# Radix select in a Macaron block on one Trainium2 core: the digit from PSUM in one step, ACT's raw sum

## The chip, the cores and the metric

One core of a Trainium2 chip runs the whole program in one launch. The metric is the device time of a run in microseconds; the median of several runs is given, and one more execution is taken by the hardware profiler. The engines are PE (matmul), DVE (vector), ACT (scalar), POOL (GpSimd) and SP, which issues DMAs.

## What is computed

A Macaron block over 2,048 tokens (4 x 512) of width 128: a half-weighted mixture of experts, a scan in the place of attention, and the same mixture again, each added to the residual. The part that matters here is expert choice, where each of 8 experts picks its 256 most probable tokens:

```python
probs = jax.nn.softmax(logits, axis=-1)
gates, idx = jax.lax.top_k(probs.T, cap)      # cap = 2048 // 8 = 256
xe = xn[idx]
...
out = jnp.zeros((T, h), x.dtype).at[flat_idx].add(weighted)
gate_sums = jnp.zeros((T, 1), x.dtype).at[flat_idx].add(gates.reshape(-1, 1))
out = out / jnp.maximum(gate_sums, 1e-09)
```

## The kernel before

Every engine has its own program, written out by hand, and engines meet only through semaphores. `Chain.link` lets an engine wait for its own last instruction before the next one that reads its result; `Chain.mark` counts an instruction without waiting.

An FFN layer (`ffn_act`, `ffn_dve`, `ffn_pe` with k = 0 and 1) normalises the tokens, computes router logits and softmax, and writes rows of tokens and probabilities to DRAM. Then it needs, for each expert, the 256th largest probability. The kernel finds it by a radix search over the bits of the float, which for positive floats order as integers do. The 128 partitions are 8 experts times 16 candidates. `quad`, four banks of PSUM, holds on each of an expert's 16 partitions the same 2,048 probabilities. In round d (`DIGITS` = 7 rounds, `SHIFTS` = 26, 22, ..., 2) partition g of an expert tests the prefix found so far with the digit g put in at bit `SHIFTS[d]`:

- DVE makes `cand` (integers, L725 and L731) and `cand_neg` (L708), the same times -2^60.
- DVE counts in `compared` (L710) how many of the first 1,024 tokens reach the candidate, into `passing`. ACT passes over the other 1,024 with Sign (L519) and sums the signs: tokens above less tokens below, in `sign_sum`. An operation with such a sum shows as two rows, the pass and an accumulator read. A lowest bit set beforehand keeps these tokens off the candidates, so there are no zeros among the signs.
- ACT turns its sum into `needed` (L522): how many of DVE's tokens the candidate needs to get 256 in all.
- DVE compares (L720): `enough` is 1 where `passing` is at least `needed`.
- PE multiplies by `same_bf`, the block matrix that adds over an expert's 16 partitions (L1000). The count of candidates with enough, less one, is the digit.
- DVE takes the count less one as an integer (`digit`, L728), shifts it and ORs it into the next candidate (L731). `prefix` follows in the next round, beside the passes (L715).

After seven rounds the last two bits are found by three candidates on a smaller table (L734 to L745), then DVE and PE rank the picked tokens (L748 to L774), and token numbers `token_i` (L793) release POOL, which gathers the rows (L434), two indirect DMAs an expert. PE, ACT and DVE compute each expert's layers, and POOL scatters and adds the outputs (L446). SP reads the sums back, and DVE adds them to `xres` (L833).

The order on each engine around the change: ACT waits for the last transposes (`cand_ps`, L516), runs the rounds, and then copies `prob_t` (L525). DVE starts the first pass as soon as its half of `quad` is there. PE runs one matmul a round and nothing else. The constants `cf` come by SP's queue early on; the cast of the block matrix is L866. The bank that takes the count is `bank[1]` in every round.

Of the kernel before, what the change touches and what calls it, by code (L numbers as in the profile page):

```python
# [21 lines left out]
P = 128  # L22
# [34 lines left out]
for _name, _width in (("ident", P), ("below", P), ("same", P), ("tile_of", TILES), ("slot", CAP), ("part", CT),  # L57
                      ("half", CT), ("parity", 2), ("third", 3), ("right", 1), ("base", 2)):
    CF[_name] = (sum(w for _, w in CF.values()), _width)
# [3 lines left out]
def constant_tables():  # L63
# [15 lines left out]
    f[:, at["base"]] = (g * P)[:, None] * f[:, at["parity"]]  # L79
    i = np.zeros((P, 2 * DIGITS + 1 + LOW), np.int32)  # L80
# [25 lines left out]
def build(nc, x, attn_w, attn_b, freq_w, freq_b, out_w, out_b, proj_w, proj_b, identity,  # L106
          norm_w, router_wt, router_b, blob, fc2_b, const_f, const_i, out):
    ctx = ExitStack()
    with ctx:
# [19 lines left out]
        def const(name):  # L129
# [28 lines left out]
        needed = sb("needed", [P, 1])  # L158
# [104 lines left out]
            "cand_neg": "DVE: candidates for ACT to compare with",  # L263
            "needed": "ACT: how many of DVE's tokens a candidate needs",
# [203 lines left out]
        def _(act):  # L468
# [9 lines left out]
            def ffn_act(k):  # L478
# [38 lines left out]
                for d in range(DIGITS):  # L517
                    act.wait_ge(f["cand_neg"], d + 1)
                    chain.link(nc.scalar.activation(  # L519
                        signs[:, :], quad[:, :, :].rearrange("p a b -> p (a b)")[:, own_tiles * P:TOKENS], ACT.Sign,  # L520
                        bias=cand_neg[:, 0:1], scale=SIGN_SCALE, accum_out=sign_sum[:, :]))
                    nc.scalar.activation(needed[:, :], sign_sum[:, :], ACT.Copy, scale=-0.5,  # L522
                                         bias=float(CAP - SIGN_TILES * P / 2)).then_inc(f["needed"], 1)
# [93 lines left out]
        def _(dve):  # L617
# [78 lines left out]
            def ffn_dve(k):  # L696
# [5 lines left out]
                link(nc.vector.memset(prefix[:, :], 0))  # L702
                dve.wait_ge(f["cand_ps"], own_tiles // TPB)

                link(nc.vector.tensor_tensor(cand[:, :], prefix[:, :], ci[:, 0:1], ALU.bitwise_or))
                for d in range(DIGITS):

                    nc.vector.tensor_scalar(cand_neg[:, :], cand[:, :].bitcast(F32), -SIGN_SCALE, None, ALU.mult)\  # L708
                        .then_inc(f["cand_neg"], 1)
                    chain.mark(nc.vector.tensor_scalar(  # L710
                        compared[:, :], quad[:, :, :].rearrange("p a b -> p (a b)")[:, 0:own_tiles * P],
                        cand[:, :].bitcast(F32), None, ALU.is_ge, ALU.add, accum_out=passing[:, :]))
                    if d:

                        chain.mark(nc.vector.scalar_tensor_tensor(  # L715
                            prefix[:, :], digit[:, :], ci[:, DIGITS + d - 1:DIGITS + d], prefix[:, :],
                            ALU.logical_shift_left, ALU.bitwise_or))
                    chain.wait()
                    dve.wait_ge(f["needed"], d + 1)
                    nc.vector.tensor_scalar(enough[:, :], passing[:, :], needed[:, :], None, ALU.is_ge)\  # L720
                        .then_inc(f["enough"], 1)
                    last = d == DIGITS - 1
                    if not last:

                        link(nc.vector.tensor_tensor(cand[:, :], prefix[:, :], ci[:, d + 1:d + 2], ALU.bitwise_or))  # L725

                    dve.wait_ge(f["digit_ps"], d + 1)
                    link(nc.vector.tensor_scalar(digit[:, :], bank[1][:, 0:1], -1.0, 0.0, ALU.add, ALU.max))  # L728
                    shift = ci[:, DIGITS + d:DIGITS + d + 1]
                    found = prefix if last else cand  # L730
                    link(nc.vector.scalar_tensor_tensor(found[:, :], digit[:, :], shift, found[:, :],  # L731
                                                        ALU.logical_shift_left, ALU.bitwise_or))
# [133 lines left out]
            nc.vector.tensor_copy(same_bf[:, :], const("same")).then_inc(s_setup, 1)  # L866
# [351 lines left out]
```

## Time and profile before

| what | us |
|---|---|
| median of 3 runs | 360.43 (359.63 to 360.61) |
| the profiled execution, its own time | 358.79 |
| its span in the profile | 357.0 |

| engine | busy us | share |
|---|---|---|
| PE | 224.7 | 63% |
| DVE | 215.4 | 60% |
| ACT | 163.7 | 46% |
| POOL | 98.6 | 28% |

Times in rows are microseconds from the span's start unless marked ns. A row of the timeline has the start, the length, the engine, the line of the program, the operation, what it writes and reads with shapes, and in brackets how long the engine sat idle before and who released it. No engine is near full over the whole span: the stages have different limits, so the shares of busy time say little and the stage has to be read by itself. In windows, PEclk is the TensorE clock that was granted, as a share of full speed.

### The profile page before, as it was taken

The page shows a single profiled execution, that of the slowest core. Times are in us where ns is not written, and L with a number is a line of the kernel's source. Part 1 is how long each engine was busy: PE and PEld are TensorE (multiplying, and loading weights), DVE is VectorE, ACT ScalarE, POOL GpSimd, SP SyncE. Part 2 cuts the span into 40 slices and gives each one's busy share as a digit, 9 for nine tenths or more (in the row PEclk, how much of TensorE's full clock was granted, in tenths as well). Part 3 has the DMA queues.
Part 4 walks back from the last instruction along what each step waited for, and adds up shares of the span by engine and source line. Part 5 has one row for each costly group of instructions (what it writes and reads, how often), then busy time and mean ns, then how long its engine had stood idle before and what let it go on. Part 6 is the DMA issues. An engine that isn't in the chain of part 4 may idle for free.

```text
span 357.0 us, 5471 instructions
## 1 busy us (share of the span) xinstructions
PE 224.7 (63%) x1760; PEld 172.1 (48%) x1760; DVE 215.4 (60%) x786; ACT 163.7 (46%) x367; POOL 98.6 (28%) x91
## 2 busy tenths in 40 slices
PE   0960033999400789999999999986820219997000
PEld 0860032899300436666666666655710207997000
DVE  5747774234217917888888888899457761333053
ACT  2644412444200487887778887724544133342000
POOL 2245006778852000000000000000000047788802
PEclk9999999999855599999999999996555556999555
DMA  6999201234456000000000000000210002244484
GB/s 188 360 310 400 87 3 39 57 45 37 38 88 176 1 2 0 2 2 2 2 0 2 2 2 0 2 3 0 76 50 0 1 23 57 47 39 37 36 221 141
DMA packets 26663, 22.97 MB, mean 64 GB/s; under 512 B 3088, under 2 KB 24336, under 8 KB 26128
## 3 DMA queue, kind: packets, MB, share of 16 engines
q1 hardware_dynamic: 20432, 14.14, 12.8%
q0 software_dynamic: 6208, 8.52, 12.4%
q8 instruction: 14, 0.23, 0.3%
q14 instruction: 9, 0.07, 0.1%
HBM read 13.09 MB, written 9.57 MB: 63 GB/s over the span
## 4 chain that ended last, share of the span: by engine, by line
PE 37%; POOL 19%; DVE 18%; issue 11%; ACT 7%; DMA 5%; SPq 0%; DVEq 0%; POOLq 0%
POOL acc L446 11%; POOL taken L434 8%; PE quad L1089 6%; PE bank L1145 5%; PE quad L1128 5%; PE pair L1128 5%; ACT signs L519 4%; PE quad L1092 4%; PE pair L971 3%; PE bank L961 2%; DMA acc<-y_gated,token_i 2%; DMA acc_sb<-acc 2%; DVE stats L624 2%; DVE xres L833 2%; PE pair L1113 2%
## 5 line engine op out<-in xcount | busy, mean ns | idle before, releaser
L434 POOL DMA_INDIRECT taken<-rows,token_i x32 | 30.6, 957 | 205.9 <-DVE token_i L793 196.7
L446 POOL DMA_INDIRECT acc<-y_gated,token_i x32 | 50.0, 1562 | 9.8 <-issue 9.8
L543 ACT ACTIVATE hidden<-quad,weights 128x256 f32<-128x256 f32 x64 | 26.8, 470 | 42.9 <-PE quad L1041 42.6
L1041 PE MATMUL quad<-taken_t,weights 128*128 128x256 f32 x128 | 35.2, 424 | 1.6 <-DVE taken_t L804 1.6
L961 PE MATMUL bank<-cf,normed 128*128 128x128 f32 x48 | 11.0, 400 | 39.4 <-DVE normed L655 39.3
L833 DVE SCALAR_TENSOR_TENSOR xres<-acc_sb,gate_sum,xres 128x128 f32<-128x128 f32 x48 | 14.5, 367 | 29.1 <-DMA acc_sb<-acc 26.6
L1055 PEld LDWEIGHTS pair<-weights,hidden 128*128 128x128 f32 x256 | 30.8, 192 | 0.7
L1055 PE MATMUL pair<-weights,hidden 128*128 128x128 f32 x256 | 30.8, 275 | 0.0
L812 DVE TENSOR_TENSOR y_sum<-pair,fc_bias 128x256 f32<-128x256 f32 x16 | 6.8, 424 | 38.2 <-PE pair L1055 38.2
L1041 PEld LDWEIGHTS quad<-taken_t,weights 128*128 128x128 f32 x128 | 26.0, 214 | 6.7 <-DVE taken_t L804 3.2
L474 ACT ACTIVATE normed<-xres,shift_by,newton 128x128 f32<-128x128 f32 x24 | 9.9, 482 | 40.7 <-DVE shift_by L648 40.7
L961 PEld LDWEIGHTS bank<-cf,normed 128*128 128x128 f32 x48 | 8.4, 205 | 41.2 <-DVE normed L655 31.4
L883 DVE SCALAR_TENSOR_TENSOR frac<-turns,phase 128x256 f32<-128x256 f32 x36 | 15.3, 425 | 17.6 <-ACT turns L559 17.2
L556 ACT ACTIVATE phase<-quad,freq_col 128x256 f32<-128x256 f32 x36 | 17.0, 473 | 17.7 <-PE quad L1092 17.7
L519 ACT ACTIVATE signs<-quad,cand_neg 128x1024 bf16<-128x1024 f32 x14 | 15.6, 1113 | 19.0 <-DVE cand_neg L708 15.9
L1000 PE MATMUL bank<-enough,same_bf 128*128 128x1 bf16 x14 | 2.6, 184 | 34.2 <-DVE enough L720 34.2
L1145 PE MATMUL bank<-cf,q_tok 128*128 128x128 f32 x144 | 23.6, 287 | 0.0
L1089 PE MATMUL quad<-q,freq_sb 128*64 128x256 f32 x144 | 23.5, 404 | 0.0
L587 ACT ACTIVATE q<-bank 128x512 f32<-128x512 f32 x36 | 20.9, 580 | 4.3 <-PE bank L1145 4.3
L1092 PE MATMUL quad<-q,freq_sb 128*64 128x256 f32 x144 | 21.7, 379 | 0.0
L1128 PE MATMUL quad<-out_w_sb,waves 64*128 64x128 f32 x288 | 20.9, 285 | 1.0 <-ACT waves L594 1.0
L1128 PEld LDWEIGHTS quad<-out_w_sb,waves 64*128 64x128 f32 x288 | 17.5, 187 | 8.0 <-ACT waves L594 8.0
(153 smaller groups left out, 475.8 us busy)
## 6 DMA issues: line engine op xcount, KB each, us to landing
weights<-in_blob SPq DMA_DIRECT2D x8, 514.0 KB, 8.6
acc<-acc_sb POOLq DMA_DIRECT2D x4, 1024.0 KB, 8.1
acc_sb<-acc SPq DMA_DIRECT2D x16, 256.0 KB, 3.9
rows<-normed SPq DMA_DIRECT2D x4, 544.0 KB, 3.9
xres<-in_x SPq DMA_DIRECT2D x4, 256.0 KB, 3.6
out<-xres SPq DMA_DIRECT2D x4, 256.0 KB, 3.1
fc_bias<-in_fc_b SPq DMA_DIRECT2D x1, 512.0 KB, 6.0
taken<-rows,token_i POOLq DMA_INDIRECT x32, 2.6
```

Source lines behind the costliest of these rows:

```text
L434: nc.gpsimd.indirect_dma_start(out=taken[:, e, c, :], out_offset=None, in_=rows_dram[k], in_offset=bass.IndirectOffsetOnAxis(ap=token_i[:, ...
L446: nc.gpsimd.indirect_dma_start(out=acc_dram[k][e % 2], out_offset=bass.IndirectOffsetOnAxis(ap=token_i[:, n:n + 1], axis=0), in_=y_gated[: ...
L519: chain.link(nc.scalar.activation(signs[:, :], quad[:, :, :].rearrange("p a b -> p (a b)")[:, own_tiles * P:TOKENS], ACT.Sign, bias=cand_n ...
L543: ins = nc.scalar.activation(hidden[:, e % 2, ft, :], quad[:, 2 * (e % 2) + half, t * CAP:(t + 1) * CAP], ACT.Gelu, bias=weights[:, e, FF ...
L833: ins = nc.vector.scalar_tensor_tensor(xres[:, g, :], acc_sb[:, par, g, :], gate_sum[:, g:g + 1], xres[:, g, :], ALU.mult, ALU.add)
L961: ins = nc.tensor.transpose(bank[b % 2][:, t * P:(t + 1) * P], normed[:, b * TPB + t, 0:C], ident)
L1041: ins = nc.tensor.matmul(quad[:, 2 * (e % 2) + ft // 2, (ft % 2) * CAP:(ft % 2 + 1) * CAP], weights[:, e, ft * P:(ft + 1) * P], taken_t[:, ...
L1055: ins = nc.tensor.matmul(bank[2 + e % 2][:, c * P:(c + 1) * P], hidden[:, e % 2, ft, c * P:(c + 1) * P], weights[:, e, FF + ft * C:FF + (f ...
L1089: nc.tensor.matmul(quad[half * NF:(half + 1) * NF, b % 2, 0:HALF], freq_sb[:, 1, :], q[:, b, PAD + half * HALF:PAD + (half + 1) * HALF], s ...
L1092: ins = nc.tensor.matmul(quad[half * NF:(half + 1) * NF, b % 2, 0:HALF], freq_sb[:, 0, :], q[:, b, PAD + half * HALF - shift:PAD + (half + ...
L1128: nc.tensor.matmul(z_ps[:, half, t * P:(t + 1) * P], waves[rows, b % 2, wave, t * P:(t + 1) * P], out_w_sb[rows, wave, :], start=t == 0 an ...
L1145: ins = nc.tensor.transpose(bank[b % 2][:, t * P:(t + 1) * P], q_tok[:, b % 2, t, :], ident)
```

## The change

The reduction over an expert's candidates leaves out the first one (digit 0, which always has enough), so that the count is the digit itself with no "less one": the rows of `same_bf` for g = 0 are multiplied by the new constant `later`, which is 0 there. The prefix found so far is kept as a float, `found`, and the next candidates are one operation from PSUM: count times 2^shift plus `cand_from`, where `cand_from` is `found` plus the constant `step` (g times 2^shift) of the next round. The last two digits, whose bits don't fit a float's mantissa, go through integers. The count alternates between `bank[1]` and `bank[3]`. ACT computes `cand_neg` for itself from `cand`, and hands over the raw `sign_sum`; DVE adds the constant to its own count (`passing_more`) and compares.

```diff
-                      ("half", CT), ("parity", 2), ("third", 3), ("right", 1), ("base", 2)):
+                      ("half", CT), ("parity", 2), ("third", 3), ("right", 1), ("base", 2), ("step", 7), ("later", 1)):
...
+    f[:, at["step"]] = g[:, None] * 2.0 ** np.array(SHIFTS)[None]
+    f[:, at["later"]] = (g > 0)[:, None]
...
                 for d in range(DIGITS):
-                    act.wait_ge(f["cand_neg"], d + 1)
-                    chain.link(nc.scalar.activation(
+                    act.wait_ge(f["cand"], d + 1)
+                    chain.link(nc.scalar.activation(cand_neg[:, :], cand[:, :].bitcast(F32), ACT.Copy,
+                                                    scale=-SIGN_SCALE))
+                    nc.scalar.activation(
                         signs[:, :], quad[:, :, :].rearrange("p a b -> p (a b)")[:, own_tiles * P:TOKENS], ACT.Sign,
-                        bias=cand_neg[:, 0:1], scale=SIGN_SCALE, accum_out=sign_sum[:, :]))
-                    nc.scalar.activation(needed[:, :], sign_sum[:, :], ACT.Copy, scale=-0.5,
-                                         bias=float(CAP - SIGN_TILES * P / 2)).then_inc(f["needed"], 1)
+                        bias=cand_neg[:, 0:1], scale=SIGN_SCALE, accum_out=sign_sum[:, :]).then_inc(f["signed"], 1)
...
-                link(nc.vector.memset(prefix[:, :], 0))
+                chain.mark(nc.vector.memset(found[:, :], 0.0))
+                nc.vector.tensor_copy(cand[:, :], ci[:, 0:1]).then_inc(f["cand"], 1)
                 dve.wait_ge(f["cand_ps"], own_tiles // TPB)
-
-                link(nc.vector.tensor_tensor(cand[:, :], prefix[:, :], ci[:, 0:1], ALU.bitwise_or))
                 for d in range(DIGITS):
 
-                    nc.vector.tensor_scalar(cand_neg[:, :], cand[:, :].bitcast(F32), -SIGN_SCALE, None, ALU.mult)\
-                        .then_inc(f["cand_neg"], 1)
-                    chain.mark(nc.vector.tensor_scalar(
+                    dve.wait_ge(f["cand"], d + 1)
+                    link(nc.vector.tensor_scalar(
                         compared[:, :], quad[:, :, :].rearrange("p a b -> p (a b)")[:, 0:own_tiles * P],
                         cand[:, :].bitcast(F32), None, ALU.is_ge, ALU.add, accum_out=passing[:, :]))
+                    link(nc.vector.tensor_scalar(passing_more[:, :], passing[:, :],
+                                                 float(SIGN_TILES * P / 2 - CAP), None, ALU.add))
+                    dve.wait_ge(f["signed"], d + 1)
+                    nc.vector.scalar_tensor_tensor(enough[:, :], sign_sum[:, :], -0.5, passing_more[:, :],
+                                                   ALU.mult, ALU.is_le).then_inc(f["enough"], 1)
+
                     if d:
-
-                        chain.mark(nc.vector.scalar_tensor_tensor(
-                            prefix[:, :], digit[:, :], ci[:, DIGITS + d - 1:DIGITS + d], prefix[:, :],
+                        link(nc.vector.scalar_tensor_tensor(
+                            found[:, :], bank[3 - 2 * (d % 2)][:, 0:1], float(2 ** SHIFTS[d - 1]),
+                            found[:, :], ALU.mult, ALU.add))
+                    if d < DIGITS - 2:
+                        link(nc.vector.tensor_tensor(cand_from[:, :], found[:, :], const("step")[:, d + 1:d + 2],
+                                                     ALU.add))
+                    dve.wait_ge(f["digit_ps"], d + 1)
+                    count = bank[1 + 2 * (d % 2)][:, 0:1]
+                    if d < DIGITS - 2:
+                        nc.vector.scalar_tensor_tensor(cand[:, :], count, float(2 ** SHIFTS[d]), cand_from[:, :],
+                                                       ALU.mult, ALU.add).then_inc(f["cand"], 1)
+                    elif d < DIGITS - 1:
+                        link(nc.vector.scalar_tensor_tensor(prefix[:, :], count, float(2 ** SHIFTS[d]), found[:, :],
+                                                            ALU.mult, ALU.add))
+                        nc.vector.tensor_tensor(cand[:, :], prefix[:, :], ci[:, d + 1:d + 2], ALU.bitwise_or)\
+                            .then_inc(f["cand"], 1)
+                    else:
+                        link(nc.vector.tensor_copy(digit[:, :], count))
+                        link(nc.vector.scalar_tensor_tensor(
+                            prefix[:, :], digit[:, :], ci[:, DIGITS + d:DIGITS + d + 1], prefix[:, :],
                             ALU.logical_shift_left, ALU.bitwise_or))
-                    chain.wait()
-                    dve.wait_ge(f["needed"], d + 1)
-                    nc.vector.tensor_scalar(enough[:, :], passing[:, :], needed[:, :], None, ALU.is_ge)\
-                        .then_inc(f["enough"], 1)
...
-                    dve.wait_ge(f["digit_ps"], d + 1)
-                    link(nc.vector.tensor_scalar(digit[:, :], bank[1][:, 0:1], -1.0, 0.0, ALU.add, ALU.max))
...
-            nc.vector.tensor_copy(same_bf[:, :], const("same")).then_inc(s_setup, 1)
+            nc.vector.tensor_scalar(same_bf[:, :], const("same"), const("later"), None, ALU.mult).then_inc(s_setup, 1)
...
-                    nc.tensor.matmul(bank[1][:, 0:1], same_bf[:, :], enough[:, :], start=True, stop=True)\
+                    nc.tensor.matmul(bank[1 + 2 * (d % 2)][:, 0:1], same_bf[:, :], enough[:, :], start=True, stop=True)\
```

## Rows read from the trace of the kernel before

**Rows 1.** The page's chain that ended last: shares of the span by line
```profile
POOL acc L446 11%; POOL taken L434 8%; PE quad L1089 6%; PE bank L1145 5%; PE quad L1128 5%; PE pair L1128 5%; ACT signs L519 4%; PE quad L1092 4%; PE pair L971 3%; PE bank L961 2%; DMA acc<-y_gated,token_i 2%; DMA acc_sb<-acc 2%; DVE stats L624 2%; DVE xres L833 2%; PE pair L1113 2%
```

**Rows 2.** Windows, us: length, each engine busy (instructions), PEclk, DMA share, GB/s; six rounds of each search
```profile
26.41:43.06 16.65, 1.09 (x6) 0.62 (x6) 13.36 (x49) 8.55 (x19) 5.08 (x7) 1.00 0.67 264
...
262.02:278.51 16.49, 1.11 (x6) 0.62 (x6) 12.86 (x49) 8.55 (x19) 0.00 (x0) 0.50 0.00 0
```

**Rows 3.** Timeline, round 1 of the second search: start us, us, engine, line
```profile
263.04 0.15 DVE L708 TENSOR_SCALAR cand_neg<-cand 128x1 f32<-128x1 f32 x1
263.11 1.27 DVE L710 TENSOR_SCALAR_CACHE_REDUCE compared<-quad,cand 128x1024 bf16<-128x1024 f32 x1
263.23 1.11 ACT L519 ACTIVATE signs<-quad,cand_neg 128x1024 bf16<-128x1024 f32 x1 [1.31 <-DVE cand_neg L708]
264.24 0.19 ACT L519 ACTIVATION_READ_ACCUMULATOR signs<-quad,cand_neg 128x1 f32 x1
264.31 0.08 DVE L710 DVE_READ_ACCUMULATOR compared<-quad,cand 128x1 f32 x1
...
264.46 0.20 ACT L522 ACTIVATE needed<-sign_sum 128x1 f32<-128x1 f32 x1
264.77 0.22 DVE L720 TENSOR_SCALAR enough<-passing,needed 128x1 bf16<-128x1 f32 x1 [0.25 <-ACT needed L522]
264.90 0.15 DVE L725 TENSOR_TENSOR cand<-prefix,ci 128x1 int32<-128x1 int32 x1
...
265.05 0.18 PE L1000 MATMUL bank<-enough,same_bf 128*128 128x1 bf16 x1 [2.56 <-DVE enough L720]
265.34 0.16 DVE L728 TENSOR_SCALAR digit<-bank 128x1 int32<-128x1 f32 x1 [0.29 <-PE bank L1000]
265.53 0.22 DVE L731 SCALAR_TENSOR_TENSOR cand<-digit,ci,cand 128x1 int32<-128x1 int32 x1
265.78 0.15 DVE L708 TENSOR_SCALAR cand_neg<-cand 128x1 f32<-128x1 f32 x1
```

**Rows 4.** Groups of DVE: a scalar_tensor_tensor with an immediate scalar, eight columns
```profile
L642 DVE SCALAR_TENSOR_TENSOR newton<-newton 128x8 f32<-128x8 f32 x6 | 1.0, 167 | 0.2
```

**Rows 5.** Timeline, end of round 2 of the first search
```profile
31.52 0.52 DVE L715 SCALAR_TENSOR_TENSOR prefix<-digit,ci,prefix 128x1 int32<-128x1 int32 x1
...
32.07 0.22 DVE L720 TENSOR_SCALAR enough<-passing,needed 128x1 bf16<-128x1 f32 x1
```

**Rows 6.** Timeline, round 0 of the second search
```profile
260.48 1.11 ACT L519 ACTIVATE signs<-quad,cand_neg 128x1024 bf16<-128x1024 f32 x1 [1.54 <-PE quad L988]
...
262.02 0.22 DVE L720 TENSOR_SCALAR enough<-passing,needed 128x1 bf16<-128x1 f32 x1 [2.48 <-ACT needed L522]
```

**Rows 7.** Timeline, round 6 of the second search and what follows it
```profile
278.51 0.22 DVE L720 TENSOR_SCALAR enough<-passing,needed 128x1 bf16<-128x1 f32 x1 [0.25 <-ACT needed L522]
...
279.00 0.16 DVE L728 TENSOR_SCALAR digit<-bank 128x1 int32<-128x1 f32 x1 [0.28 <-PE bank L1000]
...
279.45 0.16 DVE L734 TENSOR_TENSOR cand_low<-prefix,ci 128x3 int32<-128x3 int32 x1
```

**Rows 8.** Timeline, set-up: constants landed, first transposes, bf16 block matrix, first exponentials
```profile
8.95 2.39 POOL L425 DMA_DIRECT2D acc<-acc_sb  x4 [6.28 <-DMA router_bias<-in_router_b]
...
9.21 1.94 PE L961 MATMUL bank<-cf,normed 128*128 128x128 f32 x8 [9.21 <-DVE normed L655]
...
14.58 0.21 DVE L866 CAST same_bf<-cf 128x128 bf16<-128x128 f32 x1
...
17.19 0.25 ACT L501 ACTIVATE expd<-logits 128x64 f32<-128x64 f32 x1
```

**Rows 9.** Windows: gathers to last scatter of either layer, and the attention scan between
```profile
54.53:102.60 48.07, 33.44 (x208) 30.15 (x208) 13.53 (x52) 15.46 (x34) 38.63 (x31) 0.93 0.32 43
...
134.00:230.50 96.50, 96.40 (x1038) 65.39 (x1038) 80.77 (x206) 75.78 (x173) 0.00 (x0) 1.00 0.01 1
...
289.95:338.25 48.30, 33.55 (x208) 30.16 (x208) 13.30 (x52) 14.21 (x33) 38.85 (x31) 0.82 0.33 43
```

More of the change, by code:

```diff
@@ L157, in build @@
         sign_sum = sb("sign_sum", [P, 1])
-        needed = sb("needed", [P, 1])
+        passing_more = sb("passing_more", [P, 1])
+        found = sb("found", [P, 1])
+        cand_from = sb("cand_from", [P, 1])
         cand_low = sb("cand_low", [P, LOW], I32)
@@ L262, in build @@
             "prob_t": "ACT: the same in SBUF",
-            "cand_neg": "DVE: candidates for ACT to compare with",
-            "needed": "ACT: how many of DVE's tokens a candidate needs",
+            "cand": "DVE: a round's candidates",
+            "signed": "ACT: its tokens above a candidate less those below",
             "enough": "DVE: whether enough tokens reach a candidate",
@@ L719, in ffn_dve @@
-                    dve.wait_ge(f["needed"], d + 1)
-                    nc.vector.tensor_scalar(enough[:, :], passing[:, :], needed[:, :], None, ALU.is_ge)\
-                        .then_inc(f["enough"], 1)
-                    last = d == DIGITS - 1
-                    if not last:
-                        link(nc.vector.tensor_tensor(cand[:, :], prefix[:, :], ci[:, d + 1:d + 2], ALU.bitwise_or))
-                    dve.wait_ge(f["digit_ps"], d + 1)
-                    link(nc.vector.tensor_scalar(digit[:, :], bank[1][:, 0:1], -1.0, 0.0, ALU.add, ALU.max))
@@ L729, in ffn_dve @@
[L729 to L732, printed above, removed]
+                    link(nc.vector.tensor_scalar(passing_more[:, :], passing[:, :],
+                                                 float(SIGN_TILES * P / 2 - CAP), None, ALU.add))
```

## The prediction

> **What bounds the kernel now.** I read the page's chain first, for what ends last: `signs`, ACT's pass over its half of the tokens in each round of the radix search, has 4% of the span there [rows 1]. Then the windows, for the search as a stretch: from the first `enough` (the verdict on a round's candidates) to the last, six rounds take 16.65 us in the first layer and 16.49 in the second, 2.75 us a round [rows 2]. PE is busy for 1.1 us of each, and in the second the granted clock is 0.50 of full speed with the rounds no longer: PE's speed does not set this stage. Then the timeline of one round, for who waits for whom [rows 3]. It is one closed ring with no slack. Start to start, in us: `cand_neg` to `signs` 0.19; `signs` to its accumulator read 1.01; that to `needed` 0.22; to `enough` 0.31; to the matmul 0.28; to `digit` 0.29; to `cand` 0.19; to the next `cand_neg` 0.25. The sum is 2.74. DVE's own pass, `compared`, starts earlier and its read-out begins 1.20 later, at 264.31, so it waits for ACT. Whatever leaves this ring leaves it six times a search; only `signs` itself cannot shrink.
>
> A second thing to see is the price of a hand-off. Where an engine waits once, the next operation begins 0.03 or 0.04 after the last one's end. Where DVE first waits for itself and then for another engine, the gap is 0.11: `needed` ends 264.66, `enough` begins 264.77; the matmul ends 265.23, `digit` begins 265.34 [rows 3]. When its own wait passes last, the gap is 0.03 again: a slow `prefix` ends 32.04, `enough` begins 32.07 [rows 5].
>
> **The change, part by part.** The new ring is `cand` (DVE), its negation (ACT), `signs`, accumulator read, `enough`, matmul, `cand`.
>
> *`digit` goes.* Minus 0.19. The candidate is made by one scalar_tensor_tensor from PSUM with immediate scalars. The trace has none of that shape. Below, nothing on DVE that computes is cheaper than the 0.15 of a one-column tensor_scalar; above stands the 0.22 of the present integer form, whose scalar is a column [rows 3]. With an immediate scalar and eight columns it is 0.167 [rows 4], the same instruction, so I take 0.16 and keep 0.15 to 0.22. With 0.04 of hand-off ACT starts at 0.20. Reading PSUM seems to cost nothing: `digit` from PSUM takes 0.16, `cand_neg` from SBUF 0.15 [rows 3]. The Trainium skill, "VectorE: DVE Perf Modes", in its section on the TRN2 errata, gives PSUM sources about twice the fixed cycles of SBUF ones; by its figures that would be an estimated 0.06 us on each new PSUM-reading operation. No term here uses that; what a dearer operation does is a rival below.
>
> *Negation goes to ACT.* The nearest row is `needed`, a one-column ACT Copy with immediates: 0.20 [rows 3]; with 0.03 of hand-off on ACT itself, 0.23. On DVE it was 0.15 and 0.04, so this leg is 0.04 dearer. Bounds 0.19 and 0.31 (0.20 with the dear gap). I take 0.23, as the new wait is a single one. The Trainium skill, "ScalarE: Activation LUTs", Rules for kernel authors, says to multiply on VectorE rather than ScalarE; by the rows that would be the 0.04 back, some 0.5 us over both searches, less what it holds up `compared`.
>
> *`needed` goes.* Its 0.22 before and 0.31 after become the read's 0.19 plus 0.11 of a double wait: 0.30 instead of 0.53, bounds 0.22 and 0.30. Its arithmetic becomes `passing_more` on DVE and a factor in `enough`.
>
> *`enough`* becomes an operation with an immediate: 0.16, again 0.15 to 0.22. The matmul began 0.06 after its end, so 0.22 instead of 0.28. The matmul to `cand` stays 0.29, a double wait as before.
>
> Sum of the ring: 0.20 + 0.23 + 1.01 + 0.30 + 0.22 + 0.29 = 2.25, so 0.50 less a round.
>
> *What moved beside the ring, and its cover.* DVE from `cand`: `compared` at 0.20, its read at 1.40, `passing_more` at 1.52, done with its own wait at 1.71. ACT allows `enough` at 0.20 + 0.23 + 1.01 + 0.30 = 1.74. The cover is 0.03 thin. After `enough` DVE updates `found` and makes `cand_from`; `cand` queues behind them. `found` begins 0.07 after `enough` starts (L725 began 0.13 after a 0.22 operation [rows 3]), then 0.20 and 0.19: ready at 0.46, against 0.22 + 0.29 = 0.51 from PE. Two alternating banks let `found` read the last count while PE writes the next. Without cover each hundredth shows in each round.
>
> *The exceptions.* Round 0: ACT's negation now queues behind its wait for the transposes, so `signs` begins 0.23 after 260.48; it meets `enough` at 260.48 + 0.23 + 1.01 + 0.30 = 262.02, where it stood [rows 6]. Gain nil. The step from round 5 to 6 makes the integer prefix first and then an OR, one operation of 0.20 more: 2.45, a gain of 0.30. After the last `enough`, `cand_low` followed at 0.94, with a single wait before `digit` (0.49 after `enough`) [rows 7]. Now `found` stands ahead of it and makes that wait double: 0.22 + 0.29 + 0.19 + 0.25 = 0.95. Gain minus 0.01.
>
> *Set-up.* Eight more columns on 668 of constants, about 1% of one early load: the last constant had landed by 8.95 and PE's start at 9.21 was released by DVE, not by it [rows 8]. The masked block matrix takes perhaps 0.07 longer than its cast at 14.58, beneath exponentials that start at 17.19 [rows 8]. Both nothing; uncovered they would cost under 0.1 each.
>
> A search gains 5 x 0.50 + 0.30 - 0.01 = 2.79, two gain 5.6. What follows is a serial chain to the first gather, and then GpSimd's gathers and scatters at their own pace: 48.07 and 48.30 us at a granted clock of 0.93 and 0.82 [rows 9]. They begin when token numbers come, so the gain passes whole. The profiled execution took 358.79 (span 357.0), hence 353.2. It lies 1.6 under the median of 360.43; from the median: **354.8**.
>
> **Rivals.**
> *The new operations are dear* (0.09). If they cost 0.22 like the integer form, `cand` and `enough` each lose 0.06: a round gains 0.38, the odd step 0.18, the end loses 0.07; two searches gain 4.0: 356.4. For it: only the present form of that operation reads 0.22. Against: [rows 4]. The errata rule named above leads the same way.
> *DVE ends last* (0.08). If `passing_more` and the wait after it meet the 0.11 gap instead of 0.03, DVE is ready at 1.87, not 1.71, so 0.13 is lost in each of twelve rounds, 1.6: 356.4. For it: the thin cover. Against: two own waits in a row show 0.03.
> *The gain is absorbed* (0.03). The rewrite is worth nothing if the gathers wait for something other than the search; then 360.4. Against: the chain runs through every round.
> *Slower, by the clock in the attention scan* (0.04). PE is busy for 96.4 of 96.5 us there at 1.00 [rows 9]. Should the shift leave part of it at the low level, PE-bound work takes twice as long, so each us of the scan's stretch at that level costs 0.5. From 11 us on it eats the 5.6; at 16 us the time is 360.43 - 5.6 + 8 = 362.8. For it: the clock does drop elsewhere. Against: what PE does just before the scan is unchanged, only earlier.
>
> **The numbers.** The forecast itself has 0.76. Its low bound: if both double waits show 0.03, DVE's legs decide, 1.71 for 1.74 and 0.46 for 0.51, 0.08 a round, 1.0 in all: 353.8; half of the runs' spread of 1 us takes that to 353.3. The high end holds both rivals at 356.4 and the same half-spread, rounded up: 357.2. About 0.3% (1.1 us) is what a measurement here can tell. Faster 0.93, same 0.03, slower 0.04.
>
> **What would show it.** In the changed profile: rounds of 2.25; `enough` 0.16 long; `signs` 0.43 after `cand`; `enough` 0.30 after ACT's read; `cand` 0.29 after the matmul; six rounds in 13.7 us; no change in round 0; the gathers 2.8 and 5.6 us earlier. Wrong if `enough` follows DVE's `passing_more`, if `cand` follows `cand_from`, or if the scan's clock leaves 1.00.

## The result, and the profile of the changed kernel

The changed kernel takes 355.39 us in the median of 4 runs (354.75 to 356.41), the kernel before 360.39. The ratio is 0.9862 with a 95% interval of 0.9835 to 0.9889: 5.0 us faster, where 5.6 were forecast. Timed again beside the experiments it is 0.9852 (0.9836 to 0.9867), 5.1 us. The profiled execution took 354.75 us with a span of 352.7, so 4.0 and 4.3 under the profiled execution before.

First the ring, in the timeline of the changed kernel's second search (`cand` of round 0 to `cand` of round 1). These rows answer to [rows 3].

```profile
260.41 0.16 DVE L731 SCALAR_TENSOR_TENSOR cand<-bank,cand_from 128x1 int32<-128x1 f32 x1 [0.28 <-PE bank L1010]
260.60 0.20 ACT L523 ACTIVATE cand_neg<-cand 128x1 f32<-128x1 f32 x1 [0.80 <-DVE cand L731]
260.60 1.28 DVE L712 TENSOR_SCALAR_CACHE_REDUCE compared<-quad,cand 128x1024 bf16<-128x1024 f32 x1
260.84 1.11 ACT L525 ACTIVATE signs<-quad,cand_neg 128x1024 bf16<-128x1024 f32 x1
261.81 0.08 DVE L712 DVE_READ_ACCUMULATOR compared<-quad,cand 128x1 f32 x1
261.85 0.19 ACT L525 ACTIVATION_READ_ACCUMULATOR signs<-quad,cand_neg 128x1 f32 x1
261.93 0.15 DVE L715 TENSOR_SCALAR passing_more<-passing 128x1 f32<-128x1 f32 x1
262.14 0.16 DVE L718 SCALAR_TENSOR_TENSOR enough<-sign_sum,passing_more 128x1 bf16<-128x1 f32 x1
...
262.36 0.19 PE L1010 MATMUL pair<-enough,same_bf 128*128 128x1 bf16 x1 [2.06 <-DVE enough L718]
262.41 0.16 DVE L726 TENSOR_TENSOR cand_from<-found,cf 128x1 f32<-128x1 f32 x1
262.66 0.16 DVE L731 SCALAR_TENSOR_TENSOR cand<-pair,cand_from 128x1 int32<-128x1 f32 x1
```

From `cand` to `cand` it is 2.25 us, against 2.75. Start to start, each hand-off reads: ACT starts 0.19 after `cand`; `signs` 0.24 after the negation; the accumulator read 1.01 later; `enough`, now 0.16 long, 0.29 after that; the matmul 0.22 later; `cand` 0.30 after it. Beside it runs DVE's own line: `passing_more` starts at 261.93. An operation of this size and its wait take 0.19, so DVE could have let `enough` go at 262.12. It goes at 262.14.

Round 0 and the end of the second search answer to [rows 6] and [rows 7]. ACT's first `signs` starts 0.23 after the negation, and `enough` 1.54 after ACT's first step, as before; `cand_low` is 0.96 behind the last `enough`, before 0.94.

```profile
258.36 0.20 ACT L523 ACTIVATE cand_neg<-cand 128x1 f32<-128x1 f32 x1 [1.54 <-PE quad L998]
258.59 1.11 ACT L525 ACTIVATE signs<-quad,cand_neg 128x1024 bf16<-128x1024 f32 x1
...
259.90 0.16 DVE L718 SCALAR_TENSOR_TENSOR enough<-sign_sum,passing_more 128x1 bf16<-128x1 f32 x1 [2.40 <-ACT signs L525]
```

```profile
273.57 0.16 DVE L718 SCALAR_TENSOR_TENSOR enough<-sign_sum,passing_more 128x1 bf16<-128x1 f32 x1
...
274.53 0.16 DVE L744 TENSOR_TENSOR cand_low<-prefix,ci 128x3 int32<-128x3 int32 x1
```

The windows, cut at the first and last `enough` of each search and from the first gather to the last scatter, answer to [rows 2] and [rows 9]. The columns are as there.

```profile
26.41:40.66 14.25, 1.09 (x6) 0.62 (x6) 12.36 (x41) 8.55 (x19) 5.01 (x7) 1.00 0.78 305
52.15:100.30 48.15, 33.03 (x208) 29.82 (x208) 13.22 (x52) 15.46 (x34) 38.71 (x32) 0.92 0.32 43
133.00:229.00 96.00, 95.51 (x1026) 64.41 (x1020) 81.20 (x207) 75.61 (x172) 0.00 (x0) 1.00 0.01 1
259.90:273.57 13.67, 1.11 (x6) 0.62 (x6) 11.80 (x41) 8.54 (x19) 0.00 (x0) 0.50 0.00 0
285.02:333.28 48.26, 32.84 (x208) 29.73 (x208) 13.22 (x52) 14.21 (x33) 38.81 (x32) 0.82 0.32 43
```

The second search fell from 16.49 to 13.67, the first only from 16.65 to 14.25. GpSimd's stretch is unchanged, 48.15 and 48.26 us against 48.07 and 48.30. The gathers begin 2.38 and 4.93 us earlier, where 2.8 and 5.6 were forecast. The difference of the spans adds up, taken from the starts in the two timelines: -2.40 in the first search, -2.82 in the second, +0.06 from the searches to the last scatters of both layers, +0.19 from the last scatter of the first layer to the first `enough` of the second, and +0.67 from the last scatter to the end (18.75 us before, 19.42 now). That makes -4.3.

Why the first search gained less is in its timeline. Its steps are 2.53, 2.25, 2.54, 2.24, 2.25 and 2.44.

```profile
26.11 0.67 POOL L410 TENSOR_TENSOR rest<-rest,parts 128x256 f32<-128x256 f32 x1
...
26.41 0.38 DVE L718 SCALAR_TENSOR_TENSOR enough<-sign_sum,passing_more 128x1 bf16<-128x1 f32 x1 [2.38 <-ACT signs L525]
...
31.19 0.75 POOL L416 TENSOR_TENSOR bias<-pick 128x256 bf16<-128x256 f32 x1
31.27 0.15 DVE L722 SCALAR_TENSOR_TENSOR found<-pair,found 128x1 f32<-128x1 f32 x1
...
31.46 0.50 DVE L726 TENSOR_TENSOR cand_from<-found,cf 128x1 f32<-128x1 f32 x1
31.99 0.16 DVE L731 SCALAR_TENSOR_TENSOR cand<-bank,cand_from 128x1 int32<-128x1 f32 x1
```

`enough` takes 0.38 instead of 0.16 and ends at 26.79, when GpSimd's two-input operation ends (26.78). `cand_from` takes 0.50 and ends at 31.96, again with GpSimd's (31.94). Both read two tiles in SBUF. `found`, which reads one of its two inputs from PSUM, took its usual 0.15 beneath the same GpSimd operation. The slow `prefix` of [rows 5], with two tiles in SBUF, was the same thing: it ended at 32.04, and a GpSimd operation at 32.01.

The same stretch of the kernel before, at the first `enough`:

```profile
26.21 0.67 POOL L406 TENSOR_TENSOR rest<-rest,parts 128x256 f32<-128x256 f32 x1
26.41 0.22 DVE L720 TENSOR_SCALAR enough<-passing,needed 128x1 bf16<-128x1 f32 x1 [2.48 <-ACT needed L522]
26.54 0.35 DVE L725 TENSOR_TENSOR cand<-prefix,ci 128x1 int32<-128x1 int32 x1
```

The old `enough`, one tile and a scalar column, took its usual 0.22 beneath GpSimd's operation. The `cand` behind it was held (0.35 instead of 0.15), but it stood off the ring, as PE's count was not yet there. So the change did two things at once: it took the slack away, and it gave `enough`, which is on the ring, a form that can be held.

The chain that ended last, by line, has `compared` now, where `signs` stood in [rows 1]:

```profile
POOL acc L450 8%; PE quad L1051 7%; PE quad L1099 6%; PE bank L1155 5%; PE quad L1138 5%; PE pair L1138 5%; PE pair L1065 5%; DVE compared L712 4%; PE quad L1102 4%; PE pair L981 3%; DVE stats L628 2%; DVE xres L843 2%; DMA acc<-y_gated,token_i 2%; DMA acc_sb<-acc 2%; PE bank L971 2%
```

That reads as if DVE's pass had become the limit. The experiments say otherwise.

### The profile page after: what moved, and what is told of

Its sections match the earlier page's. It is cut to its first block, busy times and chain, and to the rows that moved or that the text cites. A ratio compares the mean times of both kernels' runs of the same rounds, so it can differ in the third digit from the quotient of the medians.

```text
span 352.7 us, 5461 instructions
## 1 busy us (share of the span) xinstructions
PE 223.0 (63%) x1760; PEld 171.1 (49%) x1760; DVE 213.2 (60%) x774; ACT 163.8 (46%) x367; POOL 98.7 (28%) x91
## 3 DMA queue, kind: packets, MB, share of 16 engines
q1 hardware_dynamic: 20432, 14.15, 12.9%
## 4 chain that ended last, share of the span: by engine, by line
PE 48%; DVE 25%; POOL 9%; issue 7%; DMA 7%; ACT 3%; SPq 0%; DVEq 0%; POOLq 0%
POOL acc L450 8%; PE quad L1051 7%; PE quad L1099 6%; PE bank L1155 5%; PE quad L1138 5%; PE pair L1138 5%; PE pair L1065 5%; DVE compared L712 4%; PE quad L1102 4%; PE pair L981 3%; DVE stats L628 2%; DVE xres L843 2%; DMA acc<-y_gated,token_i 2%; DMA acc_sb<-acc 2%; PE bank L971 2%
## 5 line engine op out<-in xcount | busy, mean ns | idle before, releaser
L1051 PE MATMUL quad<-taken_t,weights 128*128 128x256 f32 x128 | 34.3, 416 | 1.8 <-DVE taken_t L814 1.8
L843 DVE SCALAR_TENSOR_TENSOR xres<-acc_sb,gate_sum,xres 128x128 f32<-128x128 f32 x48 | 15.6, 388 | 30.8 <-DMA acc_sb<-acc 27.9
L1138 PE MATMUL pair<-out_w_sb,waves 64*128 64x128 f32 x288 | 20.9, 285 | 0.6 <-ACT waves L598 0.6
L1138 PEld LDWEIGHTS pair<-out_w_sb,waves 64*128 64x128 f32 x288 | 17.5, 187 | 7.3 <-ACT waves L598 7.3
```

The lines of the kernel that those rows point to most:

```text
L843: ins = nc.vector.scalar_tensor_tensor(xres[:, g, :], acc_sb[:, par, g, :], gate_sum[:, g:g + 1], xres[:, g, :], ALU.mult, ALU.add)
L1051: ins = nc.tensor.matmul(quad[:, 2 * (e % 2) + ft // 2, (ft % 2) * CAP:(ft % 2 + 1) * CAP], weights[:, e, ft * P:(ft + 1) * P], taken_t[:, ...
L1138: nc.tensor.matmul(z_ps[:, half, t * P:(t + 1) * P], waves[rows, b % 2, wave, t * P:(t + 1) * P], out_w_sb[rows, wave, :], start=t == 0 an ...
```

## The experiments

The same measures of every run's own profile, in us (steps are from `enough` to `enough`; the usual step is that of rounds 1 to 4):

| kernel | median | ratio to before (95%) | usual step | six rounds, first / second search | last scatter to end |
|---|---|---|---|---|---|
| before | 359.9 | 1 | 2.75 | 16.65 / 16.49 | 18.75 |
| changed, first profile | 355.39 | 0.9862 (0.9835 to 0.9889) | 2.25 | 14.25 / 13.67 | 19.42 |
| e0_after_again | 354.81 | 0.9852 (0.9836 to 0.9867) | 2.25 | 14.42 / 13.68 | 19.59 |
| e1_raw_only | 359.11 | 0.9976 (0.9965 to 0.9988) | 2.67 | 16.77 / 16.02 | 19.29 |
| e2_digit_only | 357.86 | 0.9931 (0.9905 to 0.9958) | 2.49 | 15.70 / 15.14 | 19.65 |
| e3_negate_dve | 354.72 | 0.9855 (0.9837 to 0.9872) | 2.28 | 14.62 / 14.16 | 19.16 |
| e4_dve_more | 357.12 | 0.9926 (0.9901 to 0.9951) | 2.41 | 15.25 / 14.91 | 18.75 |
| e5_init | 355.44 | 0.9870 (0.9841 to 0.9899) | 2.25 | 14.17 / 13.68 | 20.31 |
| e6_join | 353.59 | 0.9839 (0.9795 to 0.9883) | 2.17 | 14.00 / 13.17 | 19.71 |
| e7_join_init | 354.07 | 0.9833 (0.9807 to 0.9858) | 2.12 | 14.00 / 12.89 | 20.62 |
| e8_pool_late | 355.80 | 0.9879 (0.9855 to 0.9903) | 2.25 | 13.74 / 13.67 | 19.41 |
| e9_all | 352.59 | 0.9796 (0.9769 to 0.9823) | 2.12 | 12.95 / 12.88 | 19.64 |
| e11_control | 352.69 | 0.9796 (0.9771 to 0.9820) | 2.12 | 13.40 / 12.89 | 19.61 |
| e10_bias_dve | 353.28 | 0.9799 (0.9778 to 0.9819) | 2.12 | 12.95 / 12.88 | 19.86 |

The ratios are to runs of the kernel before on the same chip as the experiment; its median there was 359.7 to 360.2. The last column is the reason to read an effect of a few tenths in the steps and not in the total: the DMAs and sums after the last scatter take 18.75 to 20.62 us from one profile to the next, and that of the kernel before is among the shortest.

**The changed kernel again.** 

> The changed kernel once more, timed in five rounds. Theory (the ring of waits was shortened by 0.50 us a round): about 5.0 to 5.6 us under the kernel before, ratio 0.984 to 0.987, and rounds of 2.25 us in the second search. In the first search two rounds are longer, 2.5 us, as in the first profile of it, where an operation of DVE with two SBUF inputs meets a two-input operation of GpSimd. Rival (that was chance): the first search also takes 13.7 us for its six rounds.

Measured: 0.9852, steps of 2.25 and 13.68 in the second search, and again two long steps in the first, 2.71 and 2.54. It was not chance.

**Only the raw sum**, on the kernel before:

```diff
-                    chain.link(nc.scalar.activation(
-                        signs[:, :], ...
-                    nc.scalar.activation(needed[:, :], sign_sum[:, :], ACT.Copy, ...
+                    nc.scalar.activation(
+                        signs[:, :], ... accum_out=sign_sum[:, :]).then_inc(f["needed"], 1)
...
+                    link(nc.vector.tensor_scalar(passing_more[:, :], passing[:, :], ..., None, ALU.add))
+                    nc.vector.scalar_tensor_tensor(enough[:, :], sign_sum[:, :], -0.5, passing_more[:, :],
```

> The kernel before with one edit: ACT hands over its raw sum, and DVE makes passing_more. Theory (a round ends with whichever side is last): DVE's own line is compared, prefix, passing_more, ready 0.07 + 1.20 + 0.25 + 0.19 = 1.71 us after cand_neg, where enough stood at 1.73; so the round loses only 0.02 there and 0.06 by the shorter enough: rounds of 2.66 to 2.67, and 1.4 to 1.6 us in all, ratio 0.996. Rival (each edit is worth its own term): rounds of 2.45, 4.1 us in all, ratio 0.989.

Measured: steps of 2.67 in all rounds of the second search. Its timeline, round 2:

```profile
266.63 0.19 ACT L519 ACTIVATION_READ_ACCUMULATOR signs<-quad,cand_neg 128x1 f32 x1
266.70 0.08 DVE L708 DVE_READ_ACCUMULATOR compared<-quad,cand 128x1 f32 x1
266.70 0.22 DVE L713 SCALAR_TENSOR_TENSOR prefix<-digit,ci,prefix 128x1 int32<-128x1 int32 x1
266.95 0.15 DVE L717 TENSOR_SCALAR passing_more<-passing 128x1 f32<-128x1 f32 x1
267.14 0.16 DVE L720 SCALAR_TENSOR_TENSOR enough<-sign_sum,passing_more 128x1 bf16<-128x1 f32 x1
```

ACT's read ends at 266.82, but `enough` starts at 267.14, right behind `passing_more`, which queued behind `prefix`. ACT's 0.23 saved are worth 0.02, and the shorter `enough` 0.06. In total 0.8 us, less than expected: the first search gained nothing, with two steps of 3.01 and 3.08. In that search GpSimd held `cand` once (0.65 instead of 0.15) and `prefix` twice (0.30 and 0.62 instead of 0.22). So the edits are not additive: the raw sum is worth 0.08 a round alone, but 0.21 on top of the other edit (e2_digit_only and e3_negate_dve below, steps of 2.49 and 2.28), which takes `prefix` from between `compared` and `enough`.

**Only the digit.** The changed kernel with `cand_neg` on DVE and `needed` on ACT again (counted on the semaphores `cand` and `signed`):

```diff
-                    act.wait_ge(f["cand"], d + 1)
-                    chain.link(nc.scalar.activation(cand_neg[:, :], cand[:, :].bitcast(F32), ACT.Copy, ...
+                    act.wait_ge(f["cand"], 2 * (d + 1))
...
+                    nc.scalar.activation(needed[:, :], sign_sum[:, :], ACT.Copy, ...
...
-                    link(nc.vector.tensor_scalar(passing_more[:, :], passing[:, :], ...
+                    nc.vector.tensor_scalar(cand_neg[:, :], cand[:, :].bitcast(F32), -SIGN_SCALE, None, ALU.mult)
-                    nc.vector.scalar_tensor_tensor(enough[:, :], sign_sum[:, :], -0.5, passing_more[:, :],
+                    nc.vector.tensor_scalar(enough[:, :], passing[:, :], needed[:, :], None, ALU.is_ge)
```

> The changed kernel with ACT's part as before: cand_neg on DVE, needed on ACT, so that only the masked count and the candidate from PSUM are new. Theory: the digit's 0.19 goes and the candidate is 0.05 cheaper, so rounds of 2.50, the integer step 2.70, 0.07 lost at the end: 2.3 us in all, ratio 0.9935. Rival (found and cand_from now stand ahead of cand and eat the gain): rounds of 2.6 or more, ratio 0.997 or higher.

Measured: 2.49, the integer step 2.69, ratio 0.9931. The masked count and the candidate from PSUM bring 0.26 a round, with `found` and `cand_from` covered.

**The negation back on DVE**, ahead of `compared`, the rest as changed; the edit is the first hunk above and the line that makes `cand_neg`.

> The changed kernel with the negation back on DVE, ahead of compared. Theory (DVE has no cover): ACT's leg is 0.04 shorter, but compared starts 0.07 later and DVE is ready at 1.78 us after cand instead of 1.71, so enough follows DVE and the round is 2.30 instead of 2.25; round 0 gains 0.23, because ACT no longer negates between the transposes and signs. Level with the changed kernel within 0.3 us. Rival (multiplying is cheaper on DVE, and ACT's leg ends last): rounds of 2.21, and 1 us under the changed kernel.

Measured: steps of 2.28, not 2.30 and far from 2.21, and a median 0.1 from the changed kernel's. `enough` followed `passing_more` by 0.19. A round is 0.03 longer; round 0 is 0.24 shorter (`enough` 1.34 after the last transpose, before 1.58). So here it is no matter which engine multiplies.

**DVE one operation longer:**

```diff
-                                                 float(SIGN_TILES * P / 2 - CAP), None, ALU.add))
+                                                 float(SIGN_TILES * P / 2 - CAP) - 1.0, None, ALU.add))
+                    link(nc.vector.tensor_scalar(passing_more[:, :], passing_more[:, :], 1.0, None, ALU.add))
```

> The changed kernel with one more one-column operation of DVE, and its wait, between passing_more and enough (0.19 to 0.21 us). It measures DVE's cover. Theory (ACT allows enough last, DVE is ready 0.02 to 0.03 before): the round grows by 0.17, to 2.42, about 2 us in all. Rival 1 (DVE already ends last): by the whole 0.20, to 2.45. Rival 2 (there is ample cover): no change.

```profile
265.14 0.19 ACT L525 ACTIVATION_READ_ACCUMULATOR signs<-quad,cand_neg 128x1 f32 x1
265.22 0.15 DVE L715 TENSOR_SCALAR passing_more<-passing 128x1 f32<-128x1 f32 x1
265.41 0.15 DVE L717 TENSOR_SCALAR passing_more<-passing_more 128x1 f32<-128x1 f32 x1
265.60 0.16 DVE L719 SCALAR_TENSOR_TENSOR enough<-sign_sum,passing_more 128x1 bf16<-128x1 f32 x1
```

Measured: steps of 2.41, 0.16 to 0.17 more for 0.19 added. DVE's cover in the changed kernel is therefore 0.02 to 0.03, as the prediction had it. The last step of this run's second search (2.86) and that of the run before (2.76) was 0.26 and 0.29 longer than its like in the first search; there DVE stood idle for 0.29 and 0.32 between `passing_more` and `enough`, though ACT's sum was there. What held it stays open.

**DVE one operation shorter.** The constant goes into the initial value of the sum that `compared` makes, and `passing_more` goes:

```diff
-                        cand[:, :].bitcast(F32), None, ALU.is_ge, ALU.add, accum_out=passing[:, :]))
-                    link(nc.vector.tensor_scalar(passing_more[:, :], passing[:, :], ...
+                        cand[:, :].bitcast(F32), float(SIGN_TILES * P / 2 - CAP), ALU.is_ge, ALU.add,
+                        accum_out=passing[:, :]))
```

> The changed kernel without passing_more: its constant is the initial value of the sum in compared. DVE is ready 0.20 us earlier. Theory (ACT and the 0.11 gap of a double wait decide): rounds stay at 2.25, nothing gained beyond 0.02 a round. Rival (DVE's line ends last, as the chain of the changed kernel's page names compared): rounds of 2.2 or less, 0.5 us or more in all.

```profile
264.12 0.08 DVE L711 DVE_READ_ACCUMULATOR compared<-quad,cand 128x1 f32 x1
264.16 0.19 ACT L524 ACTIVATION_READ_ACCUMULATOR signs<-quad,cand_neg 128x1 f32 x1
264.45 0.16 DVE L716 SCALAR_TENSOR_TENSOR enough<-sign_sum,passing 128x1 bf16<-128x1 f32 x1 [0.25 <-ACT signs L524]
```

Measured: 2.25, unchanged. `passing` is there at 264.20, and `enough` still starts 0.29 after ACT's read began, 0.10 after it ended. ACT and the hand-off decide, not `compared`, which the chain of the profile names.

**Waits made single**, by counting both events on one semaphore:

```diff
-                    link(nc.vector.tensor_scalar(passing_more[:, :], ..., ALU.add))
-                    dve.wait_ge(f["signed"], d + 1)
+                    nc.vector.tensor_scalar(passing_more[:, :], ..., ALU.add).then_inc(f["signed"], 1)
+                    dve.wait_ge(f["signed"], 2 * (d + 1))
...
-                        link(nc.vector.tensor_tensor(cand_from[:, :], ...))
-                    dve.wait_ge(f["digit_ps"], d + 1)
+                        nc.vector.tensor_tensor(cand_from[:, :], ...).then_inc(f["digit_ps"], 1)
+                    dve.wait_ge(f["digit_ps"], min(2 * (d + 1), 2 * DIGITS - 1))
```

(In round 5 `found` counts in the place of `cand_from`; round 6, which has no use for `found`, drops it.)

> The changed kernel with each double wait of DVE made single: passing_more counts on the semaphore of ACT's sum, cand_from on the one of PE's count, and DVE waits for both at once. Theory (the gap is 0.11 where DVE waits twice and 0.03 where it waits once): enough follows DVE's own line at 1.71 instead of 1.74, cand follows cand_from at 0.46 instead of 0.51: rounds of 2.17, 1.0 us in all. Rival (the 0.11 is the way from one engine to another, whatever the count of waits): rounds of 2.25.

```profile
261.92 0.19 PE L1014 MATMUL pair<-enough,same_bf 128*128 128x1 bf16 x1 [1.97 <-DVE enough L718]
261.96 0.16 DVE L730 TENSOR_TENSOR cand_from<-found,cf 128x1 f32<-128x1 f32 x1
262.16 0.16 DVE L735 SCALAR_TENSOR_TENSOR cand<-pair,cand_from 128x1 int32<-128x1 f32 x1
```

Measured: 2.17. `cand` follows `cand_from` by 0.20 and the matmul by 0.24, which was 0.30. In the second search `enough` follows ACT's read by 0.27, which was 0.29, as `passing_more` now ends last there.

**Both.** With the constant in `compared` as well, `compared` itself counts on `signed`.

> Both: single waits, and the constant in the initial value of compared's sum. Theory: with DVE ready early, enough follows ACT's read by 0.22 instead of 0.30: rounds of 2.11 to 2.13, six rounds in 12.9 us in the second search, 1.7 us in all under the changed kernel. Rival (the gap does not depend on the waits): rounds of 2.25, level.

```profile
263.47 0.08 DVE L711 DVE_READ_ACCUMULATOR compared<-quad,cand 128x1 f32 x1
263.50 0.19 ACT L524 ACTIVATION_READ_ACCUMULATOR signs<-quad,cand_neg 128x1 f32 x1
263.73 0.16 DVE L716 SCALAR_TENSOR_TENSOR enough<-sign_sum,passing 128x1 bf16<-128x1 f32 x1 [0.18 <-ACT signs L524]
```

Measured: 2.12, six rounds in 12.89. ACT's read ends at 263.69 and `enough` starts at 263.73: a gap of 0.04 where the double wait left 0.10. The total, 354.07, was about 1 us above what was expected; the first search, with steps of 2.63 and 2.71, and a tail of 20.62 us have it.

**GpSimd's preparation moved.** The ten operations that split the attention's biases, four of them with two inputs, go behind the last scatter of the first layer:

```diff
                 for e in range(EXPERTS):
                     scatter(f, k, e)
+                if k == 0:
+                    bias_setup(chain)
```

> The changed kernel with GpSimd's preparation of the attention's biases (its four two-input operations among it) moved from the first search to behind the last scatter of the first layer, where GpSimd waits for DMAs. Theory (the two long rounds of the first search, 2.53 and 2.54 us, are DVE operations with two SBUF inputs held by GpSimd's two-input operations): all rounds of the first search 2.25, six in 13.7 us, and about 0.5 us in all, if nothing is held behind the scatters. Rival (something else in the first search, such as the weights' DMAs): the long rounds stay.

Measured: no held round is left, 2.31 and then 2.25, six in 13.74. (The 0.07 of the first step is not GpSimd's: PE's first matmul of the first search begins 0.15 after `enough` ends instead of 0.06, here as in the kernel before. Its cause is open.) But the total did not fall (355.80; interval 0.9855 to 0.9903). The conflict moved with the operations: they now meet DVE's two-input sums into `xres`.

```profile
106.73 1.61 DVE L848 SCALAR_TENSOR_TENSOR xres<-acc_sb,gate_sum,xres 128x128 f32<-128x128 f32 x4 [1.30 <-DMA acc_sb<-acc]
107.35 0.84 POOL L418 TENSOR_TENSOR pick<-pick 128x256 f32<-128x256 f32 x1
...
109.62 1.26 POOL L472 TENSOR_TENSOR acc_sb<-acc_sb 128x512 f32<-128x512 f32 x1 [0.62 <-DMA acc_sb<-acc]
109.76 3.06 DVE L848 SCALAR_TENSOR_TENSOR xres<-acc_sb,gate_sum,xres 128x128 f32<-128x128 f32 x4
111.13 1.29 POOL L472 TENSOR_TENSOR acc_sb<-acc_sb 128x512 f32<-128x512 f32 x1 [0.24 <-DMA acc_sb<-acc]
```

Four such sums take 1.14 us unheld; here they take 1.61 and then 3.06. The latter are held by two additions that GpSimd makes in every kernel; in the changed kernel one such sum was held by one of them (1.36 us at 110.35), here two are. From the first of them to the second search's first `enough` it took 158.78 us, before 156.50 and in the changed kernel 156.95. This shows the cause of the long rounds. That the new place is a bad one it does not show: in the next run, with the same move, the stretch took 156.85.

**All together**, and in round 0 ACT's negation ahead of its wait for the transposes:

```diff
-                act.wait_ge(f["cand_ps"], BATCHES)
                 for d in range(DIGITS):
                     act.wait_ge(f["cand"], d + 1)
                     chain.link(nc.scalar.activation(cand_neg[:, :], ...))
+                    if d == 0:
+                        act.wait_ge(f["cand_ps"], BATCHES)
```

> Single waits, constant in compared's initial value, GpSimd's bias preparation behind the scatters, and in round 0 ACT negates before it waits for the transposes. Theory: rounds of 2.12 in both searches, the first enough 0.3 us earlier than in the changed kernel in either layer, so 1.56 from the rounds, 0.5 from GpSimd, 0.5 from round 0: 2.5 us under the changed kernel, ratio to before about 0.978. Rival (what comes after takes it back, as the DMAs of the tail have varied by up to 2 us from run to run): ratio 0.983 as with the single waits alone.

Measured: 352.59, ratio 0.9796, both searches below 13 us; 2.2 us under the changed kernel by the medians, 2.0 by the ratios, against 2.5 expected.

**The same with GpSimd as it was:**

> Single waits, constant in compared's initial value, and ACT's first negation ahead of its wait for the transposes; GpSimd's preparation stays in the first search. Theory: the second search 12.9 us for six rounds and its first enough 0.3 us after ACT's earlier start; the first search near 14 us, as two-input operations of GpSimd hold DVE there (1.1 us more than the second); 353.3 us, ratio 0.982. Rival (GpSimd doesn't matter): both searches 12.9.

Measured: 352.69. Only one step was held here (2.57), as the rounds fall on other moments of GpSimd's work; 13.40 us. The two versions can't be told apart by their times: in the profiles, e9_all's first search is 0.45 shorter, but its first `enough` came at 26.60 instead of 26.06, for a reason that no run shows.

**The preparation on DVE**, in its wait for the second expert's rows:

```diff
                 evacuate(0)
+                if k == 0:
+                    bias_setup()
```

> The same, and the preparation of the attention's biases leaves GpSimd: DVE does it while it waits for the second expert's rows, where it idles for 4.3 us. Theory: both searches 12.9 us, nothing held behind the scatters either, so 1.1 us under the control, ratio to before about 0.979, the best of all. Rival (GpSimd's gathers are held by DVE's casts and products there, or the preparation is longer than the idle time and delays the second expert): the time from the first gather to the last scatter grows from 48.1 us by 1 us or more, and it is level with the control.

```profile
57.03 1.19 POOL L425 DMA_INDIRECT taken<-rows,token_i  x1 [0.30 <-issue]
57.43 0.29 DVE L695 CAST parts<-rest 128x256 bf16<-128x256 f32 x1
57.76 1.35 DVE L701 TENSOR_SCALAR pick<-parts,cf 128x256 f32<-128x256 bf16 x3
```

Measured: 353.28, no better than the control. The searches have their 12.9 us, but a gather's issue on GpSimd takes 1.19 instead of 0.94 beside DVE's casts, and the stretch from first gather to last scatter grew from 48.12 to 48.55. What the search gained (0.45) was given back there (0.43). The expected 1.1 us failed on the control's luck too: 13.40 in its first search, not 14.

## Why the prediction held, point by point

*The ring.* 2.25 forecast, 2.25 measured; 0.50 a round. The terms, forecast and measured: `cand` to ACT 0.20 and 0.19; negation 0.23 and 0.24; read to `enough` 0.30 and 0.29; `enough` to matmul 0.22 and 0.22; matmul to `cand` 0.29 and 0.30. The rival "the new operations are dear" did not happen: those that no row showed took 0.15 to 0.16. The Trainium skill's errata rule ("VectorE: DVE Perf Modes"), under which those that read PSUM would be dearer, doesn't show in these one-column operations: `found` from PSUM and `passing_more` from SBUF both take 0.15.

*The exceptions and the set-up.* The first `enough` stands at 26.41 in both profiles. Round 0 nil, the integer step 2.44 for 2.45, the end -0.02 for -0.01. Six rounds of the second search 13.67 for 13.7.

*The cover.* Rival "DVE ends last" did not happen, but by a hair: e4_dve_more measured a cover of 0.02 to 0.03, e3_negate_dve and e1_raw_only show what happens without it. The price of a double wait, read from gaps in the trace as 0.08, was tried directly in e6_join and e7_join_init. Making both waits single took 0.13 from a round: the gap before `enough` fell from 0.10 to 0.03, the one before `cand` from 0.11 to 0.05, where `cand_from` then ends last. So it is 0.06 to 0.07 each.

*What failed* is the step "A search gains ... 2.79, two gain 5.6". It took both searches as equal. The second gained 2.82, the first 2.40, and 2.23 in the second profile of it: 0.4 to 0.6 us are missing, because DVE's two-input operations are held by GpSimd's. The row for it was at hand, [rows 5], and was read only for its hand-off gap, not for why `prefix` took 0.52 instead of 0.21. The prediction took `enough` at 0.16 and `cand_from` at 0.19 with its wait in every round; in the first search they took up to 0.55 and 0.50. Before, the conflicts cost 0.09 over the search, at that `prefix`: the old `enough` was not held, and the other held operation was off the ring. In the tighter ring `enough` is on the path and `cand_from` has a cover of 0.05, so they cost 0.5 and 0.7 in the two profiles. e8_pool_late removed them: 13.74. With this the forecast would have been 5.0 to 5.2, which is what the medians show.

*The gain passes whole.* Yes for the gathers and scatters, 48.15 and 48.26 us, and the scan's clock stayed at 1.00; so neither "the gain is absorbed" nor "slower, by the clock" happened. The profiled execution took 354.75 where 353.2 was forecast: 0.4 of this is the first search, and 0.67 a longer tail. The tail varies by 1.9 us over all profiles. The 18.75 of the kernel before appears again in e4_dve_more, and the other profiles lie above it; but the profiled execution before was also 1.6 under its median, and the medians, 5.0 and 5.1 apart, leave little beside what the searches gained (5.22 and 5.04 in the two profiles). I read the tail as variation, but nothing here proves that a shorter search has no part in it.

## What to carry to other kernels

Where two engines pass a result back and forth, write the ring start to start with each hand-off, beside it the line of the other engine, and take the later of the two at each meeting: the raw sum alone is worth 0.08 us a round here, the digit alone 0.26, and all of it 0.50. A wait for one's own result and then for another engine cost 0.06 to 0.07 us more here than one wait on a common count. And before a search, scan or other tight loop, look for GpSimd work beneath it: it may be harmless while the loop has slack and its operations read one tile, and not after.

## What the runs showed of the hardware that was not expected

A one-column DVE operation with two tiles in SBUF, 0.16 us long, is held to the end of a two-input GpSimd operation that runs beside it. In the first searches of eleven profiles this happened 21 times, with lengths of 0.21 to 0.70 us, each ending 0.02 us after GpSimd's. The Trainium skill, "SBUF — State Buffer", section "SBUF: two separate sides", says that a DVE instruction with two SBUF inputs and a GpSimd instruction that reads SBUF exclude each other, and that the one that starts first keeps the shared ports for the whole instruction. The trace agrees for GpSimd's two-input operations. Beneath its one-input ones (tensor_scalar, 0.92 us long) they agree only in part. In the first searches two DVE operations were held, one in e1_raw_only and one in e2_digit_only:

```profile
28.59 0.30 DVE L713 SCALAR_TENSOR_TENSOR prefix<-digit,ci,prefix 128x1 int32<-128x1 int32 x1
...
27.07 0.37 DVE L726 TENSOR_TENSOR cand_from<-found,cf 128x1 f32<-128x1 f32 x1
```

GpSimd's operations began at 28.41 and 26.96, so both holds ended 0.48 us into them, and not at their end. DVE operations that came later in such an operation were not held: in the changed kernel `enough` took 0.16 at 28.94, 0.57 us into one. One that came 0.04 us into one was not held either (e11_control, 28.49). So the hold was for about the first half of the operation and not for the whole of it; here the measurement decides, and how it comes about is open. DVE's long passes over PSUM were never held (1.28 us beside any of them).
